# Attention and expert layer on 8 cores: norm weights loaded behind the latents' rows and used in the fourth key step, and 150 in place of 56 warm-up products on TensorE

## The chip, the cores and the metric

One Trainium2 chip, 8 cores on two dies (cores 0 to 3, 4 to 7). Every core runs the same program on its own 128 of 1024 tokens. The time is device microseconds (us) of the slowest core, from one launch.

## What is computed

```python
x = x + xattn(layernorm(x), ctx, Wq, Wk, Wv, Wo, q_norm_w, k_norm_w)
x = x + ffn(layernorm(x), A, B, Wr)
# xattn: kv = concat([context, latents]); q = latents @ Wq (32 heads of 128), k, v = kv @ Wk, kv @ Wv (8 heads)
#        q, k = rms_norm(q) * q_norm_w, rms_norm(k) * k_norm_w; softmax(q k^T / sqrt(128)) v; @ Wo
# ffn:   16 of 64 experts of rank 16 per token, gates by softmax over the top 16 router scores
```

x is (2, 512, 1024), the context (2, 1024, 1024), all in float32. The norm weights are two vectors of 128 numbers.

## The kernel before

Each core makes the keys and values of its batch (1536 rows: 1024 of context and 512 latents) for itself, in tiles of 128 rows. Float32 values are split into a high and a low part of type float32r, and each product is made of three (`three`, L548 to L550). ScalarE makes the high part (`split_hi`, L406), VectorE the low part (`split_lo`, L411).

The order of the work is written out by hand as a list of steps, `STEPS`, and every engine walks through it. For each of two halves of the key heads there are 12 key steps ("K"), 12 value steps ("V") and 48 attention steps ("A"). A key step makes 24 products of 512 columns for one tile of rows. The list of split jobs (`JOBS`) says in which step each piece is split; those of step -1 are done ahead of all steps: the rows of the first tile, four pieces of key weights, the rows of the second tile.

The first 50 us go so. SyncE loads everything that goes into `stage` (6 slots of 512 KB), in the order of the jobs (L472). ScalarE issues two loads that repeat the norm weights (128 numbers, 512 bytes) on all 128 partitions of `wqk`, a part of the tile `den` (L828), then does the jobs of step -1, then issues four loads of the latents' rows, `xr` (L878, 512 KB each). TensorE waits for GpSimd's constants and makes `BUSY_START` products of 128 columns from a tile of ones in 16 bits (`keep_busy`, L541), whose results nobody reads; then it waits for the first split pieces. VectorE does the low parts of step -1, a negative identity (L976) and seven small instructions that make `wn`, the product of both norm weights scaled by its largest entry, and `exp_scale` (L979 to L990). Both are used only later: `wn` in the norm of the queries, in the value steps, and `exp_scale` in the attention steps.

In a key step n VectorE makes the low part of tile n+1's rows, the norm of the keys of step n-1 (L1019), in steps 1, 2, 4 and 6 the statistics of 128 of the latents' rows (L995, after a wait for their load), the sum of squares (L1010), and in the same steps the normalised rows (L1003). ScalarE makes the high part, squares (L873), a 16-bit copy (L906), and issues the transposes that store keys and queries (L865). TensorE turns the normalised rows one step later (L671) and ScalarE stores them (L896, L899). A tile's keys land in one of three banks, so TensorE waits for the norm of three steps before.

Of the kernel before, what the change touches and what calls it, by code (L numbers as in the profile page):

```python
# [20 lines left out]
ALU = mybir.AluOpType  # L21
# [3 lines left out]
P = 128  # L25
# [21 lines left out]
UNIT_SCALE = 16.0  # L47
TINY = 1e-30

BUSY_START, BUSY_NORM = 56, 32  # L50
TAKEN = -3.0e38
E_SLOTS = 3
N_SLOTS = 4
# [24 lines left out]
QUERIES_AT = [("V", n) for n in range(2 * GRP)]  # L78
ROWS_AT = [1, 2, 4, 6]
OWN_AT = 5  # L80
OUT_AT = [8, 9, 10, 11]
SPLIT_AT = [KT - 2, KT + 1, KT + 4, 2 * KT - 3]
W_AT = [KT + 8, KT + 11, 2 * KT + 8, 2 * KT + 11]
# [128 lines left out]
def build(nc, ctx_t, x, w_kv, w_stream, wr_t, q_norm, k_norm, out):  # L212
    x_s = nc.dram_tensor("x_s", (XT, P, PIECE), F32, kind="Internal").ap()
    with ExitStack() as ctx:
# [245 lines left out]
        with nc.Block() as block:  # L460
# [363 lines left out]

            @block.scalar
            def _(act):
                for i, w in enumerate((q_norm, k_norm)):
                    act.dma_start(wqk[:, i, :], w.partition_broadcast(P)).then_inc(s_w, 16)  # L828

                def exponential(i):  # L830
                    act.wait_ge(s_score, i + 1)
                    if i >= E_SLOTS:
# [43 lines left out]
                    split_hi(act, i)  # L876
                for r in range(XT):
                    act.dma_start(xr[:, r, :], x[r]).then_inc(s_x[r], 16)  # L878
                for s, what in enumerate(STEPS):
                    kind, half, n = what  # L880
                    if kind in "KV":
                        first_jobs, jobs = jobs_at(s)
                        for i in first_jobs[:1]:
                            split_hi(act, i)
                        for m in norms_at(s - 2):
                            store_turned(m)
                        for i in first_jobs[1:]:
                            split_hi(act, i)
                        for m in norms_first(s):
                            squares(m)  # L890
                        for i in jobs:
                            split_hi(act, i)
                        if kind == "K" and half == 0 and n - 2 in ROWS_AT:
                            r = ROWS_AT.index(n - 2)
                            act.wait_ge(s_xtr, r + 1)
                            nc.scalar.activation(xr[:, r, :].rearrange("p (e c) -> p e c", e=NE), ps_wo[:, :, :],  # L896
                                                 ACT.Copy).then_inc(s_xev, 1)
                            act.wait_ge(s_xev, r + 1)
                            act.dma_start(x_s[r], xr[:, r, :]).then_inc(s_xs, 16)  # L899
                        for m in norms_at(s - 1):  # L900
                            act.wait_ge(s_kn, m + 1)
                            if m >= N_SLOTS:
                                kq_stored(act, m - N_SLOTS)
                            if NORMS[m][2] and NORMS[m][1:] == ("k", NORMS[m][2], 0):
                                act.wait_ge(s_pv, NORMS[m][2] * TILES)
                            nc.scalar.activation(n16[:, m % N_SLOTS, 0, :], kn[:, m % 2, :], ACT.Copy).then_inc(s_n16h, 1)  # L906
                        if tail_group(what, 1) is not None:
                            out_copy(half * GRP - 1)
                        if tail_group(what, 2) is not None:
                            out_hi(half * GRP - 1)  # L910
                        if kind == "V":
                            act.wait_ge(s_unit, unit("V", half, n) + 1)
                            if half:
                                act.wait_ge(s_pv, half * TILES)
                            elif n == 0:
                                act.wait_ge(s_xs, 16 * XT)
                            nc.scalar.activation(v_hi[:, n, :], ps_s[:, n % 2, :], ACT.Copy).then_inc(s_vhi, 1)
                        for m in norms_last(s):
                            squares(m)
                    else:  # L920
                        i = half * TILES + n
                        exponential(i)
                        if before(what, 1) is not None:
                            out_copy(before(what, 1))
                        prob_hi(i)
                        if before(what, 6) is not None:
                            out_hi(before(what, 6))
                        for i in JOBS_AT.get(s, []):
                            split_hi(act, i)
# [42 lines left out]
            def _(dve):  # L972
                for i in JOBS_AT[-1]:
# [1 line left out]
                dve.wait_ge(s_const, 5)  # L975
                nc.vector.tensor_scalar(minus_ident[:, :], ident[:, :], -1.0, None, ALU.mult).then_inc(s_wn, 1)  # L976

                dve.wait_ge(s_w, 32)
                nc.vector.tensor_tensor(wn[:, :], wqk[:, 0, :], wqk[:, 1, :], ALU.mult).then_inc(s_wn, 1)  # L979
                dve.wait_ge(s_wn, 2)  # L980
                nc.vector.tensor_reduce(wst[:, 0:1], wn[:, :], AX.X, ALU.max, apply_absolute_value=True)\
                    .then_inc(s_wn, 1)
                dve.wait_ge(s_wn, 3)
                nc.vector.tensor_scalar(wst[:, 1:2], wst[:, 0:1], TINY, None, ALU.max).then_inc(s_wn, 1)
                dve.wait_ge(s_wn, 4)
                nc.vector.reciprocal(wst[:, 2:3], wst[:, 1:2]).then_inc(s_wn, 1)
                nc.vector.tensor_scalar(exp_scale[:, :], wst[:, 1:2], float(DH) ** -0.5 / UNIT_SCALE ** 2, None,
                                        ALU.mult).then_inc(s_wn, 1)
                dve.wait_ge(s_wn, 6)
                nc.vector.tensor_scalar(wn[:, :], wn[:, :], wst[:, 2:3], None, ALU.mult).then_inc(s_wn, 1)  # L990
                dve.wait_ge(s_wn, 7)

                def row_stats(rows, n, e):

                    nc.vector.bn_stats(ln_st[:, e, :], rows[:, e * CW:(e + 1) * CW]).then_inc(s_lnst, 1)  # L995
# [4 lines left out]
                def layer_norm(rows, n):  # L1000

                    dve.wait_ge(s_lnr, n + 1)
                    nc.vector.tensor_scalar(rows, rows, ln_mv[:, 0:1], ln_r[:, :], ALU.subtract, ALU.mult)\  # L1003
                        .then_inc(s_xn, 1)
                    dve.wait_ge(s_xn, n + 1)

                def norm_sum(m):

# [74 lines left out]
                for s, what in enumerate(STEPS):  # L1083
                    kind, half, n = what
                    if kind in "KV":
                        first_jobs, jobs = jobs_at(s)
                        for i in first_jobs:
                            split_lo(dve, i)
                        for m in norms_at(s - 1):
                            norm(m)  # L1090
                        if kind == "K" and half == 0 and n in ROWS_AT:
                            r = ROWS_AT.index(n)
                            dve.wait_ge(s_x[r], 16)
                            for e in range(NE):
                                row_stats(xr[:, r, :], r, e)
                        for chunk in chunks_of(what):
                            largest(*chunk)
                        if tail_group(what, 1) is not None:
                            invert(half * GRP - 1)
                        if tail_group(what, 2) is not None:  # L1100
                            out_norm(half * GRP - 1)
                        for m in norms_first(s):
                            norm_sum(m)
                        for i in jobs:
                            split_lo(dve, i)
                        if kind == "V":
                            dve.wait_ge(s_vhi, half * KT + n + 1)
                            nc.vector.tensor_tensor(v_lo[:, n, :], ps_s[:, n % 2, :], v_hi[:, n, :].bitcast(F32),
                                                    ALU.subtract).then_inc(s_vlo, 1)
                        for m in norms_last(s):  # L1110
                            norm_sum(m)
                        if kind == "K" and half == 0 and n in ROWS_AT:
                            layer_norm(xr[:, ROWS_AT.index(n), :], ROWS_AT.index(n))
                        if tail_group(what, 2) is not None:
                            out_lo(half * GRP - 1)
                    else:
                        if n:
                            for chunk in chunks_of(STEPS[s - 1]):
                                largest(*chunk)
                        if before(what, 3) is not None:  # L1120
                            invert(before(what, 3))
                        if before(what, 7) is not None:
                            out_lo(before(what, 7))
                        add_exponentials(half * TILES + n)
                        if before(what, 5) is not None:
                            out_norm(before(what, 5))
                        for i in JOBS_AT.get(s, []):
                            split_lo(dve, i)
# [150 lines left out]
```

## Time and profile before

| | us |
|---|---|
| median of 3 runs | 603.25 |
| the runs | 598.94, 603.25, 657.73 |
| the profiled execution | 599.26 |
| its span on the slowest core (core 3) | 597.5 |
| spans of all cores | 594.0 to 597.5 |
| TensorE busy | 581.1 |
| VectorE, ScalarE, GpSimd busy | 410.5, 333.5, 254.3 |

The span reaches from the first to the last instruction of a core. Times in the rows are us from the span's start; PE is TensorE, PEld its weight load, DVE VectorE, ACT ScalarE, POOL GpSimd, SP SyncE; SPq and ACTq are DMA issues by these engines. L12 is line 12 of the kernel before.

### The profile page before, as it was taken

To read this page: it belongs to the slowest core of one execution; us is meant where nothing else is said; L and a number is where in the kernel's file an instruction comes from. 1 tells how busy PE (TensorE), PEld (TensorE's weight loads), DVE (VectorE), ACT (ScalarE), POOL (GpSimd) and SP (SyncE) were. 2 spreads that over 40 slices of the span, in tenths; PEclk is the share of its full clock that TensorE was granted. 3 is DMA by queue.
4 is the path that set the end of the run, shared out by engine and by line. 5 is a ranking of instruction groups with operands and counts; after the bars stand their busy time and mean duration, and the time that the engine had idled before them with its cause. 6 is when DMAs were issued, how large, how long until landed. Compare 5 with 4: busy or idle time off the path is not lost.

```text
span 597.5 us, 7369 instructions; the slowest of 8 cores (594.0 to 597.5 us)
## 1 busy us (share of the span) xinstructions
PE 581.1 (97%) x2632; PEld 424.9 (71%) x2632; DVE 410.5 (69%) x533; ACT 333.5 (56%) x453; POOL 254.3 (43%) x219
## 2 busy tenths in 40 slices
PE   3999999999999999999999999999999999999997
PEld 3888888888765566556888887888775566555776
DVE  1677666566767788977456456666666778887775
ACT  2445564445427777788354354555417777787552
POOL 0266652222207757565254553222206756567000
PEclk8899999999999999999999999999999999999999
DMA  6998749997730013233449669977730014243651
GB/s 168 336 262 202 199 89 232 233 241 199 209 105 2 0 50 127 97 115 115 143 126 206 170 156 230 251 209 212 208 88 1 2 35 137 75 141 106 194 173 39
DMA packets 56004, 87.91 MB, mean 147 GB/s; under 512 B 36256, under 2 KB 36512, under 8 KB 55968
## 3 DMA queue, kind: packets, MB, share of 16 engines
q1 hardware_dynamic: 20160, 73.41, 40.3%
q10 hardware_dynamic: 35808, 14.03, 13.8%
q8 instruction: 21, 0.34, 0.3%
q14 instruction: 15, 0.12, 0.1%
HBM read 76.41 MB, written 2.62 MB: 132 GB/s over the span
## 4 chain that ended last, share of the span: by engine, by line
PE 81%; DVE 6%; ACT 4%; issue 3%; POOL 3%; DMA 2%; ACTq 0%; SPq 0%; DVEq 0%
PE ps_s L548 11%; PE ps_s L550 11%; PE ps_s L549 11%; PE ps_c L597 3%; PE ps_pv L615 3%; PE ps_wo L548 3%; PE ps_wo L550 3%; PE ps_wo L549 3%; PE ps_s L733 3%; PE ps_pv L613 3%; PE ps_pv L612 3%; PE ps_s L739 3%; PE ps_s L734 3%; PE ps_s L735 3%; PE ps_c L548 2%
## 5 line engine op out<-in xcount | busy, mean ns | idle before, releaser
L530 POOL TENSOR_TENSOR p_lo<-e,p_hi 128x512 fp32r<-128x512 f32 x96 | 129.3, 1351 | 64.6 <-ACT p_hi L845 64.4
L548 PE MATMUL ps_s<-w_hi,kv_hi 128*128 128x512 f32 x320 | 131.2, 410 | 7.3 <-DVE w_lo L411 7.1
L550 PE MATMUL ps_s<-w_hi,kv_lo 128*128 128x512 f32 x320 | 125.8, 393 | 0.0
L549 PE MATMUL ps_s<-w_lo,kv_hi 128*128 128x512 f32 x320 | 125.6, 393 | 0.0
L411 DVE TENSOR_TENSOR s_lo<-stage,s_hi 128x1024 fp32r<-128x1024 f32 x68 | 88.5, 1307 | 47.1 <-ACT s_hi L406 43.9
L406 ACT ACTIVATE s_hi<-stage 128x1024 fp32r<-128x1024 f32 x68 | 71.3, 1055 | 78.2 <-PE ps_pv L550 33.6
L835 ACT ACTIVATE e<-ps_s,exp_scale 128x512 f32<-128x512 f32 x96 | 65.8, 685 | 44.0 <-PE ps_s L739 43.0
L411 DVE TENSOR_TENSOR kv_lo<-stage,kv_hi 128x1024 fp32r<-128x1024 f32 x52 | 65.4, 1258 | 17.6 <-ACT kv_hi L406 16.3
L548 PEld LDWEIGHTS ps_s<-w_hi,kv_hi 128*128 128x128 f32 x320 | 61.1, 191 | 20.0 <-DVE w_lo L411 8.3
L510 POOL TENSOR_TENSOR n<-kn,n 128x512 f16<-128x512 f32 x32 | 44.2, 1380 | 72.8 <-ACT n L906 72.8
L1036 DVE TENSOR_REDUCE mx<-ps_c 128x1 f32<-128x512 f32 x96 | 63.8, 681 | 9.3 <-PE ps_c L597 9.1
L550 PEld LDWEIGHTS ps_s<-w_hi,kv_lo 128*128 128x128 f32 x320 | 60.8, 190 | 13.1
L549 PEld LDWEIGHTS ps_s<-w_lo,kv_hi 128*128 128x128 f32 x320 | 60.9, 190 | 12.3
L517 POOL TENSOR_SCALAR ms<-ss 128x4 f32<-128x4 f32 x32 | 18.0, 563 | 116.1 <-DVE ss L1010 115.6
L845 ACT ACTIVATE p_hi<-e 128x512 fp32r<-128x512 f32 x96 | 60.5, 630 | 2.9
L406 ACT ACTIVATE kv_hi<-stage 128x1024 fp32r<-128x1024 f32 x52 | 54.7, 1052 | 7.1 <-DMA stage<-in_ctx_t 6.4
L1058 DVE TENSOR_TENSOR ps_den<-ps_den,e 128x512 f32<-128x512 f32 x72 | 49.7, 691 | 12.0 <-ACT e L835 11.1
L612 PE MATMUL ps_pv<-p_hi,v_hi 128*128 128x512 f32 x96 | 55.0, 573 | 0.0
L520 POOL TENSOR_TENSOR rk<-ms,minus_half 128x4 f32<-128x4 f32 x32 | 49.7, 1553 | 2.7
L906 ACT ACTIVATE n<-kn 128x512 f16<-128x512 f32 x32 | 20.0, 626 | 51.9 <-DVE kn L1019 42.9
L1010 DVE TENSOR_REDUCE ss<-sq 128x4 f32<-128x512 f32 x32 | 21.7, 679 | 30.2 <-ACT sq L873 30.1
L615 PE MATMUL ps_pv<-p_lo,v_hi 128*128 128x512 f32 x96 | 38.7, 403 | 0.7 <-POOL p_lo L530 0.7
(182 smaller groups left out, 998.4 us busy)
## 6 DMA issues: line engine op xcount, KB each, us to landing
stage<-in_w_stream SPq DMA_DIRECT2D x76, 512.0 KB, 4.2
stage<-in_ctx_t SPq DMA_DIRECT2D x32, 512.0 KB, 6.5
stage<-in_w_kv SPq DMA_DIRECT2D x20, 512.0 KB, 4.0
stage<-x_s SPq DMA_DIRECT2D x12, 512.0 KB, 4.5
xr<-in_x ACTq DMA_DIRECT2D x4, 512.0 KB, 13.2
x_s<-xr ACTq DMA_DIRECT2D x4, 512.0 KB, 3.7
xo<-in_x ACTq DMA_DIRECT2D x1, 512.0 KB, 4.0
out<-y ACTq DMA_DIRECT2D x2, 256.0 KB, 2.1
```

The lines of the kernel that those rows point to most:

```text
L406: nc.scalar.activation(hi, raw_of(i, hi), ACT.Copy).then_inc(s_jhi, 1)
L411: nc.vector.tensor_tensor(lo, raw_of(i, hi), hi.bitcast(F32), ALU.subtract).then_inc(s_jlo, 1)
L520: nc.gpsimd.tensor_tensor(rk[:, m % 2, :], ms[:, m % 2, :], minus_half[:, :], ALU.pow)\
L530: nc.gpsimd.tensor_tensor(p_lo[:, i % 3, :], e32[:, i % E_SLOTS, :], p_hi[:, i % 3, :].bitcast(F32), ALU.subtract).then_inc(s_plo, 1)
L548: nc.tensor.matmul(o, w[0], x[0], start=first, stop=False)
L549: nc.tensor.matmul(o, w[0], x[1], start=False, stop=False)
L550: return nc.tensor.matmul(o, w[1], x[0], start=False, stop=last)
L612: nc.tensor.matmul(ps_pv[:, 0, :], v_hi[:, t, cols], p_hi[:, i % 3, :], start=t == 0, stop=False)
L615: nc.tensor.matmul(ps_pv[:, 0, :], v_hi[:, t, cols], p_lo[:, i % 3, :], start=False, stop=t == KT - 1).then_inc(s_pv, 1)
L835: nc.scalar.activation(e32[:, i % E_SLOTS, :], ps_s[:, i % 2, :], ACT.Exp, scale=exp_scale[:, :])\
L845: nc.scalar.activation(p_hi[:, i % 3, :], e32[:, i % E_SLOTS, :], ACT.Copy).then_inc(s_phi, 1)
L1036: nc.vector.reduce_max(mx[:, h, c:c + 1], chunk_bank(g, e), AX.X).then_inc(s_max, 1)
```

## The change

Three edits. `BUSY_START` is 150 in place of 56. The two loads of the norm weights are issued by ScalarE behind the four loads of the latents' rows, in place of ahead of everything. The seven instructions of VectorE that wait for them go into a function `norm_weights`, which is called at the end of step 3, the fourth key step, in place of ahead of all steps.

```diff
-BUSY_START, BUSY_NORM = 56, 32
+BUSY_START, BUSY_NORM = 150, 32
...
+WEIGHTS_AT = 3
...
             @block.scalar
             def _(act):
-                for i, w in enumerate((q_norm, k_norm)):
-                    act.dma_start(wqk[:, i, :], w.partition_broadcast(P)).then_inc(s_w, 16)
-
...
                 for r in range(XT):
                     act.dma_start(xr[:, r, :], x[r]).then_inc(s_x[r], 16)
+                for i, w in enumerate((q_norm, k_norm)):
+                    act.dma_start(wqk[:, i, :], w.partition_broadcast(P)).then_inc(s_w, 16)
...
                 nc.vector.tensor_scalar(minus_ident[:, :], ident[:, :], -1.0, None, ALU.mult).then_inc(s_wn, 1)
 
-                dve.wait_ge(s_w, 32)
-                nc.vector.tensor_tensor(wn[:, :], wqk[:, 0, :], wqk[:, 1, :], ALU.mult).then_inc(s_wn, 1)
-                dve.wait_ge(s_wn, 2)
...
-                nc.vector.tensor_scalar(wn[:, :], wn[:, :], wst[:, 2:3], None, ALU.mult).then_inc(s_wn, 1)
-                dve.wait_ge(s_wn, 7)
...
+                def norm_weights():
+
+                    dve.wait_ge(s_w, 32)
+                    nc.vector.tensor_tensor(wn[:, :], wqk[:, 0, :], wqk[:, 1, :], ALU.mult).then_inc(s_wn, 1)
+                    dve.wait_ge(s_wn, 2)
...
+                    nc.vector.tensor_scalar(wn[:, :], wn[:, :], wst[:, 2:3], None, ALU.mult).then_inc(s_wn, 1)
+                    dve.wait_ge(s_wn, 7)
...
                         if kind == "K" and half == 0 and n in ROWS_AT:
                             layer_norm(xr[:, ROWS_AT.index(n), :], ROWS_AT.index(n))
+                        if s == WEIGHTS_AT:
+                            norm_weights()
```

## Rows read from the trace of the kernel before

**Rows 1.** Spans and granted clock by core:

```profile
core 3: 597.5 us, clock 0.991
core 4: 594.0 us, clock 0.993
```

**Rows 2.** Timelines of cores 4 and 3: start, duration, first real product, idle before:

```profile
11.89 0.77 PE L548 MATMUL ps_s<-w_hi,kv_hi 128*128 128x512 f32 x1 [4.96 <-DVE w_lo L411]
...
14.74 0.76 PE L548 MATMUL ps_s<-w_hi,kv_hi 128*128 128x512 f32 x1 [7.12 <-DVE w_lo L411]
```

**Rows 3.** Chain that ended last, its longest piece: start, duration:

```profile
1.16 11.10 DMA stage<-in_w_kv
```

**Rows 4.** Windows of core 3, then core 4; last columns clock, DMA share, GB/s:

```profile
6.00:12.00 6.00, 1.61 (x19) 1.44 (x17) 1.23 (x1) 1.06 (x1) 0.00 (x0) 0.87 0.64 185
12.00:18.00 6.00, 3.26 (x8) 2.62 (x9) 3.68 (x3) 4.18 (x4) 0.00 (x0) 0.50 1.02 323
...
6.00:12.00 6.00, 1.04 (x18) 0.89 (x15) 2.45 (x2) 2.11 (x2) 0.00 (x0) 0.75 1.00 324
```

**Rows 5.** Tile den, core 3, the two loads of the norm weights:

```profile
DMA to landing us min/median/max: 7.6/9.4/11.3
```

**Rows 6.** Windows of core 3, PE alone: busy (products touched), clock, DMA, GB/s:

```profile
15.73:20.00 4.27, 4.27 (x12) 0.50 1.02 339
23.31:27.85 4.54, 4.54 (x22) 1.00 0.97 339
```

**Rows 7.** Windows of core 3, all engines, the slice in which the clock fell:

```profile
10.00:11.00 1.00, 0.00 (x0) 0.00 (x0) 0.46 (x1) 0.00 (x0) 0.00 (x0) 0.74 0.58 130
```

**Rows 8.** Timelines of cores 3 and 0, the warm-up products:

```profile
1.84 5.77 PE L541 MATMUL ps_c<-ones 128*128 128x128 f16 x56 [1.84 <-POOL ones L485]
...
1.85 4.71 PE L541 MATMUL ps_c<-ones 128*128 128x128 f16 x56 [1.85 <-POOL ones L485]
```

**Rows 9.** Timeline of core 3, the first tile's last splits:

```profile
18.08 1.23 DVE L411 TENSOR_TENSOR w_lo<-stage,w_hi 128x1024 fp32r<-128x1024 f32 x1 [0.42 <-ACT w_hi L406]
19.89 1.23 DVE L411 TENSOR_TENSOR kv_lo<-stage,kv_hi 128x1024 fp32r<-128x1024 f32 x1 [0.58 <-ACT kv_hi L406]
```

**Rows 10.** Timeline of core 3, third and fourth tile and what they wait for:

```profile
28.52 0.39 PE L548 MATMUL ps_c<-w_hi,kv_hi 128*128 128x512 f32 x1
28.70 1.29 DVE L995 BATCH_NORM_STATS2 ln_st<-xr 128x6 f32<-128x512 f32 x2 [0.96 <-DMA xr<-in_x]
31.18 0.81 DVE L1003 TENSOR_SCALAR xr<-xr,ln_mv,ln_r 128x1024 f32<-128x1024 f32 x1 [0.40 <-POOL ln_r L504]
32.03 1.23 DVE L411 TENSOR_TENSOR kv_lo<-stage,kv_hi 128x1024 fp32r<-128x1024 f32 x1
34.75 0.47 PE L548 MATMUL ps_s<-w_hi,kv_hi 128*128 128x512 f32 x1
```

**Rows 11.** Timeline of core 3, issues of DMAs (start, time of all) and ScalarE behind them:

```profile
2.09 2.65 SPq L472 DMA_DIRECT2D stage<-in_w_kv  x1
...
18.80 2.66 ACTq L878 DMA_DIRECT2D xr<-in_x  x4
23.28 0.60 ACT L873 ACTIVATE sq<-ps_s 128x512 f32<-128x512 f32 x1 [3.42 <-PE ps_s L550]
...
24.86 1.25 DVE L411 TENSOR_TENSOR kv_lo<-stage,kv_hi 128x1024 fp32r<-128x1024 f32 x1 [0.19 <-ACT kv_hi L406]
```

**Rows 12.** Timeline of core 3, norm weight instructions (first, last) and the sixth tile:

```profile
21.17 0.29 DVE L979 TENSOR_TENSOR wn<-den 128x128 f32<-128x128 f32 x1
...
22.25 0.29 DVE L990 TENSOR_SCALAR wn<-wn,wst 128x128 f32<-128x128 f32 x1
...
42.10 1.23 DVE L411 TENSOR_TENSOR kv_lo<-stage,kv_hi 128x1024 fp32r<-128x1024 f32 x1 [0.26 <-ACT kv_hi L406]
...
46.68 0.39 PE L548 MATMUL ps_c<-w_hi,kv_hi 128*128 128x512 f32 x1
```

**Rows 13.** Tile xr, core 3, its loads and stores:

```profile
DMA to landing us min/median/max: 3.5/9.9/15.7
```

More of the change, by code:

```diff
@@ L976, in _ @@
                 nc.vector.tensor_scalar(minus_ident[:, :], ident[:, :], -1.0, None, ALU.mult).then_inc(s_wn, 1)
-                dve.wait_ge(s_w, 32)
-                nc.vector.tensor_tensor(wn[:, :], wqk[:, 0, :], wqk[:, 1, :], ALU.mult).then_inc(s_wn, 1)
-                dve.wait_ge(s_wn, 2)
[L981 to L989, printed above, removed]
-                nc.vector.tensor_scalar(wn[:, :], wn[:, :], wst[:, 2:3], None, ALU.mult).then_inc(s_wn, 1)
-                dve.wait_ge(s_wn, 7)
                 def row_stats(rows, n, e):
@@ L1005, in layer_norm @@
                     dve.wait_ge(s_xn, n + 1)
+                def norm_weights():
+                    dve.wait_ge(s_w, 32)
+                    nc.vector.tensor_tensor(wn[:, :], wqk[:, 0, :], wqk[:, 1, :], ALU.mult).then_inc(s_wn, 1)
+                    dve.wait_ge(s_wn, 2)
+                    nc.vector.tensor_reduce(wst[:, 0:1], wn[:, :], AX.X, ALU.max, apply_absolute_value=True)\
+                        .then_inc(s_wn, 1)
+                    dve.wait_ge(s_wn, 3)
+                    nc.vector.tensor_scalar(wst[:, 1:2], wst[:, 0:1], TINY, None, ALU.max).then_inc(s_wn, 1)
+                    dve.wait_ge(s_wn, 4)
+                    nc.vector.reciprocal(wst[:, 2:3], wst[:, 1:2]).then_inc(s_wn, 1)
+                    nc.vector.tensor_scalar(exp_scale[:, :], wst[:, 1:2], float(DH) ** -0.5 / UNIT_SCALE ** 2, None,
+                                            ALU.mult).then_inc(s_wn, 1)
+                    dve.wait_ge(s_wn, 6)
+                    nc.vector.tensor_scalar(wn[:, :], wn[:, :], wst[:, 2:3], None, ALU.mult).then_inc(s_wn, 1)
+                    dve.wait_ge(s_wn, 7)
                 def norm_sum(m):
```

## The prediction

> **What bounds the kernel now.** I read the busy times first: TensorE is busy for 581.1 of 597.5 us, so the kernel ends when TensorE has done its list, and time is won or lost only where TensorE waits or runs at its lower clock. In the first 47 us the timeline has one long wait: 7.12 us before the first real product, ended by the first split piece of the key weights [rows 2]. The change works on this stretch, so the rest is read there, on core 3, the slowest.
>
> Does time won at the start reach the end? The cores answer it, since each got its first data at another moment. Core 4 began its first real product at 11.89 us and has the shortest span, 594.0; core 3 began at 14.74 and has the longest, 597.5 [rows 1, 2]. 2.85 us at the start are 3.5 us at the end. I count a microsecond there as one at the end.
>
> Two things hold the start back. **The data:** the longest piece of the chain that ended last is 11.10 us of DMA for the first weights [rows 3]. In that time core 3's DMA engines moved 185 GB/s (6 to 12 us), and 323 in the next 6 us; core 4 had 324 already from 6 to 12 [rows 4]. The two broadcast loads of the norm weights, 64 KB each, are in flight then: they landed 7.6 and 11.3 us after issues about 0.45 apart at the very start [rows 5]. **The clock:** from 15.73 to 20.00 TensorE's granted clock is 0.50 and 12 products touch the 4.27 us, two of them begun before: 0.427 us each. From 23.31 to 27.85 it is 1.00 and 22 touch 4.54 us, again two begun before: 0.227 each [rows 6]. That is 1.2 GHz against 2.4. TensorE had been idle from 7.61 to 14.74, and the clock fell in the slice 10 to 11 (mean 0.74) [rows 7]. Before that fall the column shows 1.00, and there I trust the products instead: 56 warm-up products take 5.77 us on core 3, 103 ns each [rows 8], against 107 for a quarter of a slow product's columns and 57 for a quarter of a fast one's. Core 0 needs 4.71: it rose earlier.
>
> **150 warm-up products.** With 107 ns before the rise and 57 behind it, core 3's 55 steps in 5.77 - 0.3 us (the last product's own time) are about 47 slow and 8 quick. 149 steps are then 47 x 0.107 + 102 x 0.057 = 10.8 us, and the last product ends at 12.9. Core 0 comes to 28 slow ones and 11.9. All of it lies in the wait of 7.12 us, so the 94 added products cost nothing while data come after 12.9; if data came at 10, they would cost 2.9. The real products then begin at 2.4 GHz if the clock holds over the gap. On core 3 it fell over 2.4 us after the last warm-up product; the new gap is some 0.4 (12.9 to 13.2, below).
>
> What the clock alone gives back: about 13 products from 14.74 to 20.4 took 0.427 in place of 0.227, 2.6 us. But the first tile is fed piece by piece. Its last weight piece is split at 18.08 + 1.23 = 19.31, six products (1.36) follow, so it could end at 20.67; it ended at 23.07 (28.52, where the third tile begins, less 24 x 0.227). The second tile needs its rows split, 19.89 + 1.23 = 21.12 [rows 9, 10]. The clock gives 23.07 - 21.12 = 1.95 us there.
>
> **The broadcasts leave the start.** What they cost has no row of its own. Lower bound: their 128 KB at 323 GB/s, 0.4 us. Upper bound: they alone keep 6 to 12 us at 185 GB/s; its bytes would take 6 x 185/323 = 3.4, 2.6 us less. Core 4 had 324 GB/s with the same broadcasts, which speaks against the upper end. I take the middle, 1.5 us, and call it D. All that is fed by the start's DMAs comes 1.5 us earlier, the latents' rows too: ScalarE issues them behind its first splits.
>
> The Trainium skill ("DMA: Bandwidth & Descriptors", Specifications) gives 512 bytes as the least size that runs at line rate, and these broadcasts are 512 bytes for each partition. By that page they cost only their bytes, and the time is that of the first rival below. Core 4's rate agrees with it, core 3's does not.
>
> **What is late next**, with D = 1.5. First tile: the data allow 20.67 - 1.5 = 19.2, the warm-up 12.9 + 24 x 0.227 = 18.3; it ends at 19.2. Second: its split is done at 19.6, it ends at 25.1. Third: ends at 30.5. The eight transposes behind it need the latents' first rows normalised, 31.99 - 1.5 = 30.5. The fourth tile needs its own split, which stands on VectorE behind the statistics of those rows, and they waited for a DMA until 28.70: 32.03 + 1.23 - 1.5 = 31.8. It began at 34.75 [rows 10]. So the gain is 34.75 - 31.8 = 3.0 us, or 1.5 + D: it is this wait for the latents' rows that sets it, not the clock.
>
> **The moved issues on ScalarE.** Behind four issues that took 2.66 us from 18.80 stand two more, and behind them the first squares and the third tile's split. Lower bound: nothing, if the queue takes them at once; upper bound 2.65 each, an issue of SyncE in the same stretch. I take the mean of the four just ahead, 0.67, so 1.3 for both. ScalarE is free at 21.46 + 1.3 - 1.5 = 21.3; from the squares to the end of the third tile's split it was 26.11 - 23.28 = 2.8 [rows 11], so that split ends at 24.1 and is needed at 25.1: hidden. Behind them in the same queue stand the transposes of the keys and the stores of rows; the first to wait for a transposed slot is ScalarE four norms later, some 20 us on, which covers the 8 us that two broadcasts can take (rival 2).
>
> **The seven small VectorE instructions** ran from 21.17 to 22.54, 1.4 us, where VectorE waited for the squares of 23.28 anyway: taking them out gives nothing. In the fourth key step they stand just ahead of the sixth tile's split at 42.10, which ended at 43.33 and is needed by that tile's first product at 46.68 [rows 12]: 1.4 fits into 3.35. It costs nothing, if the weights have landed.
>
> **Sum.** 599.26 (the span of 597.5 and 1.76 around it) less 3.0 is 596.3 us. This profiled execution lies 0.3 above the lowest of the three runs shown and 4.0 below their median of 603.25; the forecast is for an execution like it.
>
> **Rivals.** (1) The broadcasts cost only bytes, D = 0.4: gain 1.9, 597.4 us. For it: core 4's 324 GB/s. Against: core 3's 185. (2) The norm weights come late. They stand behind 2 MB of rows, the last issued at about 20.8 (21.46 less one issue) and landed within 15.7, so by 36.5 [rows 13]. If they need another 11.3 us, the longer time of the start, they are there at 47.8 - 1.5 = 46.3; VectorE waits, its chain and the split take 1.4 + 1.23, and the sixth tile begins at 48.9 in place of 46.68: 2.2 us slower than before, 601.5. It is slower from a landing at 44.1 on, and eats into the gain from 41.1. Against: at the start the second landed some 4.15 us after the first (11.3 + 0.45 less 7.6); two such steps put both at 36.5 + 8.3 - 1.5 = 43.3, and by bytes they need 0.4. (3) The issues block ScalarE for 2.65 each: free at 25.3, the third tile's split ends at 28.1 against 28.52, gain 0.4, 598.9; without D it is 1.1 slower. For it: SyncE's issue took that long with three loads of its own and the two broadcasts under way, and here four loads are. Against: those four took 0.67 each. (4) The clock does not hold on the core that counts: only D remains, 597.8. Against: the gap shrinks from 7.12 us to under 2.
>
> **How the numbers follow.** Chances: forecast 0.42; (1) 0.18; (2) 0.15; (3) 0.12; (4) 0.08; small ways to both sides 0.05. The range: the best D gives 599.26 - 4.1 = 595.1, and two of the three runs of one kernel differ by 0.7%, so 592.5 below; above, (2) at 601.5 and one more, 602.5. Faster than before by over 2%, about what a measurement of this kernel can tell from no change, would need 12 us, where the whole wait and slow clock come to under 10: 0.01. Slower by over 2% 0.02, within it 0.97.
>
> **What would show it.** Right: the 150 products end near 12 to 13 us; the clock is 1.00 from the first real product on, at 0.227 spacing; the first weights land 1 to 2 us earlier and the rate from 6 to 12 us is well over 185; short waits ahead of the second and fourth tiles; spans of 594 to 595. Wrong: the warm-up ends later than the first split piece; VectorE waits for a DMA in the fourth key step; ScalarE's six issues take over 5 us; first products still 0.43 apart.

## The result, and the profile after

The kernel with the change takes 602.57 us (median of 23 runs, 600.48 to 679.38), the one before 600.60 (23 runs, 598.64 to 657.73). The ratio is 1.0037, 95% interval 1.0024 to 1.0050: about 2 us slower. The forecast was 3.0 us faster, 596.3. The profiled execution took 601.42. The comparisons leave out the executions in which one die ran at a lower clock; the highest times above are of that kind.

Lines have moved: the warm-up is L542, the three products are L549 to L551, the loads of `xr` L876, of the norm weights L878, the transposes' issue L863, the copy of turned rows L896, the store behind it L899, the seven small instructions L995 to L1006.

The spans, as in [rows 1], have parted:

```profile
core 3: 594.0 us, clock 1.000
core 4: 593.6 us, clock 0.996
...
core 6: 599.5 us, clock 0.997
```

Core 3, the slowest before, is 3.5 us faster. Core 6 had 594.9 and is 4.6 slower. When their tiles begin tells where:

| | core 3 before | core 3 after | core 6 before | core 6 after |
|---|---|---|---|---|
| first real product | 14.74 | 11.60 | 12.99 | 12.72 |
| fourth tile | 34.75 | 29.48 | 32.13 | 29.96 |
| seventh tile | 52.91 | 49.16 | 50.29 | 53.69 |
| span | 597.5 | 594.0 | 594.9 | 599.5 |

Up to the fourth tile both gain, 5.3 and 2.2 us. Then both lose, and what stands at the seventh tile (3.75 ahead, 3.4 behind) stands, to 1.2 us, at the end. On the other cores it holds to 1.75 us. Core 0, the furthest off, waits 1.1 us for normalised rows once more at 63 us.

**The start.** Timeline of core 6 after, the warm-up and the first products (compare [rows 2, 8]); windows of core 6 before, then of core 6 after (columns as in [rows 4]):

```profile
1.84 11.07 PE L542 MATMUL ps_c<-ones 128*128 128x128 f16 x150 [1.84 <-POOL ones L486]
...
7.68 1.23 DVE L412 TENSOR_TENSOR w_lo<-stage,w_hi 128x1024 fp32r<-128x1024 f32 x1 [1.17 <-ACT w_hi L407]
...
12.72 0.48 PE L549 MATMUL ps_s<-w_hi,kv_hi 128*128 128x512 f32 x1
```

```profile
2.00:6.00 4.00, 4.00 (x40) 4.00 (x39) 0.00 (x0) 0.93 (x1) 0.00 (x0) 1.00 0.65 129
6.00:12.00 6.00, 1.49 (x19) 1.31 (x17) 1.60 (x2) 2.25 (x3) 0.00 (x0) 0.85 0.89 280
```

```profile
2.00:6.00 4.00, 4.00 (x40) 4.00 (x39) 0.71 (x1) 1.07 (x2) 0.00 (x0) 1.00 1.01 254
6.00:12.00 6.00, 6.00 (x100) 6.00 (x99) 3.33 (x4) 3.19 (x4) 0.00 (x0) 1.00 1.02 298
```

With the two small loads gone the rate from 2 to 6 us is doubled on this core. The first weight piece is split at 8.91, 3.9 us earlier than on this core before (4.6 on core 3); now the warm-up, over at 12.9, is what the first product waits for. The clock does not fall.

**The stall.** Windows of core 6 before, then after, from 30 to 42 us:

```profile
30.00:36.00 6.00, 6.00 (x32) 5.05 (x31) 5.20 (x9) 3.21 (x4) 3.46 (x5) 1.00 1.16 224
36.00:42.00 6.00, 6.00 (x32) 5.03 (x31) 2.47 (x4) 3.20 (x4) 3.35 (x3) 1.00 1.10 188
```

```profile
30.00:36.00 6.00, 5.69 (x26) 4.37 (x24) 3.05 (x4) 2.07 (x3) 3.47 (x5) 1.00 1.21 72
36.00:42.00 6.00, 3.77 (x15) 3.39 (x16) 2.45 (x9) 3.08 (x4) 2.36 (x3) 0.72 1.13 83
```

The DMA engines are as busy as before (1.21, 1.13) and move a third to a half as much. From 42 to 48 us it is still 116 GB/s, against 330 before. What that holds up, timeline of core 6 after:

```profile
24.86 5.86 ACTq L863 DMA_TRANSPOSE k_t<-n  x1
...
32.69 4.33 ACTq L863 DMA_TRANSPOSE k_t<-n  x1
...
35.70 0.33 SPq L473 DMA_DIRECT2D stage<-in_w_stream  x1
...
37.06 1.02 ACT L896 ACTIVATE xr<-ps_wo 128x1024 f32<-128x1024 f32 x1 [4.23 <-issue]
...
38.23 1.94 PE L672 MATMUL ps_wo<-ident,xr 128*128 128x128 f32 x8 [2.54 <-ACT xr L896]
...
39.82 0.78 PE L549 MATMUL ps_s<-w_hi,kv_hi 128*128 128x512 f32 x1
```

ScalarE sits in the issue of a transpose of the keys, from 32.69 to 37.02. Only then does it copy the rows that TensorE has turned (L896), and the next eight turns need that tile of PSUM: TensorE waits 2.54 us. Its clock falls, the fifth tile begins at half of it (0.78 us for a product in place of 0.39). SyncE issues a load in 0.33 us in the middle of that stretch, so not every issue is held up. Before, the same two issues on this core took 1.98 each and TensorE waited for nothing:

```profile
27.05 1.98 ACTq L865 DMA_TRANSPOSE k_t<-n  x1
...
32.57 1.98 ACTq L865 DMA_TRANSPOSE k_t<-n  x1
```

Over all eight cores the first two transposes' issues took 1.23 to 3.58 us before, 2.1 on average, and 2.37 to 6.69 with the change, 4.4 on average.

**What the weights themselves did.** Timeline of core 6 after, their issues, the first use, and the landing (tile `den`; [rows 5] before):

```profile
17.16 0.45 ACTq L878 DMA_DIRECT2D den<-in_q_norm  x1
...
17.64 0.45 ACTq L878 DMA_DIRECT2D den<-in_k_norm  x1
...
40.26 0.28 DVE L995 TENSOR_TENSOR wn<-den 128x128 f32<-128x128 f32 x1
```

```profile
DMA to landing us min/median/max: 17.7/19.2/20.8
```

They landed by 38.4 us (17.64 + 20.8) and were used at 40.26 with no wait for a DMA.

### The profile page after: what moved, and what is told of

It is laid out like the page before. It is cut to its first block, busy times and chain, and to the rows that moved or that the text cites. A ratio compares the mean times of both kernels' runs of the same rounds, so it can differ in the third digit from the quotient of the medians.

```text
span 599.5 us, 7557 instructions; the slowest of 8 cores (593.6 to 599.5 us)
## 1 busy us (share of the span) xinstructions
PE 586.2 (98%) x2726; PEld 429.1 (72%) x2726; DVE 410.8 (69%) x533; ACT 332.8 (56%) x453; POOL 252.7 (42%) x219
## 4 chain that ended last, share of the span: by engine, by line
PE 74%; DVE 7%; ACT 6%; POOL 5%; issue 4%; ACTq 4%; POOLq 0%; DVEq 0%
PE ps_s L549 9%; PE ps_s L551 9%; PE ps_s L550 9%; PE ps_c L598 3%; PE ps_pv L616 3%; ACTq L863 3%; PE ps_wo L549 3%; PE ps_wo L550 3%; PE ps_wo L551 3%; PE ps_s L734 3%; PE ps_pv L614 3%; PE ps_pv L613 3%; PE ps_s L740 3%; PE ps_s L735 3%; PE ps_s L736 3%
## 5 line engine op out<-in xcount | busy, mean ns | idle before, releaser
L549 PE MATMUL ps_s<-w_hi,kv_hi 128*128 128x512 f32 x320 | 130.6, 408 | 0.6 <-DVE kv_lo L412 0.2
L551 PE MATMUL ps_s<-w_hi,kv_lo 128*128 128x512 f32 x320 | 125.1, 391 | 0.0
L549 PEld LDWEIGHTS ps_s<-w_hi,kv_hi 128*128 128x128 f32 x320 | 60.7, 190 | 13.9 <-DVE w_lo L412 1.6
L551 PEld LDWEIGHTS ps_s<-w_hi,kv_lo 128*128 128x128 f32 x320 | 60.2, 188 | 13.0
L518 POOL TENSOR_SCALAR ms<-ss 128x4 f32<-128x4 f32 x32 | 17.5, 548 | 109.4 <-DVE ss L1012 108.6
L521 POOL TENSOR_TENSOR rk<-ms,minus_half 128x4 f32<-128x4 f32 x32 | 48.1, 1502 | 2.7
```

The lines of the kernel that those rows point to most:

```text
L549: nc.tensor.matmul(o, w[0], x[0], start=first, stop=False)
L551: return nc.tensor.matmul(o, w[1], x[0], start=False, stop=last)
```

## The experiments

Ratios are against the kernel before, measured on the same chip. Experiments 1 to 4 and 9 to 12 ran on one chip in two batches, 5 to 8 on another, for which there is no comparable time of the kernel before: those four have no ratio and are compared with each other. "PE idle" is what TensorE misses of the 20 us from 30 to 50: nothing on any core before, and 0 to 3.2 us with the change (1.2, 3.1, 1.9, 1.4, 0, 2.9, 2.5, 3.2 for cores 0 to 7). The one core with none, core 4, has the shortest span.

### 1 and 2: each half of the change alone

Experiment 1 is the kernel before with the longer warm-up, 2 the changed kernel with the short one.

```diff
-BUSY_START, BUSY_NORM = 56, 32
+BUSY_START, BUSY_NORM = 150, 32
```

> Only the 150 warm-up products; the norm weights stay where they were. Theory A (the broadcasts, now in the queue just ahead of the key transposes, hold up ScalarE's issues): nothing stands ahead of the first transposes but the rows, so TensorE starts at 2.4 GHz, gains 1 to 2 us and keeps it: ratio to before 0.997 to 0.998, first transpose issues of 1.3 to 3.5 us as before. Theory B (TensorE running ahead is what fails: it brings the transposes against a queue still full of rows, whatever stands in it): the transposes come 2 us earlier at an equally full queue, their issues grow to 4 us and more, ratio 1.000 to 1.004.

> Only the move of the norm weights; 56 warm-up products. Theory A: the loss stays, since the broadcasts are still ahead of the transposes: first transpose issues of 4 to 6 us, waits of TensorE for turned rows, ratio 1.002 or more, although data come some 4 us earlier than before. Theory B: with slow first products TensorE is later against the rows than in the change, the waits shrink, ratio 0.995 to 0.999.

Experiment 1: 600.69 us, ratio 1.0009 (0.9996 to 1.0023). Experiment 2: ratio 1.0037 (1.0012 to 1.0062). The loss is the move's. The higher clock did not shorten the kernel, though it was there; window and timeline of core 1 in experiment 1:

```profile
14.00:20.90 6.90, 5.90 (x24) 1.00 1.01 342
```

```profile
14.31 0.39 PE L548 MATMUL ps_s<-w_hi,kv_hi 128*128 128x512 f32 x1
...
15.80 0.50 PE L548 MATMUL ps_s<-w_hi,kv_hi 128*128 128x512 f32 x1 [0.65 <-DVE w_lo L411]
```

TensorE runs at full clock and waits for weight pieces: the second tile begins at 20.95, before at 21.07. On this core the last weight piece was split 2.3 us later than before (19.41 against 17.13), so it does not tell what the clock is worth. Core 3 does; its second tile in experiment 1, then before:

```profile
19.35 0.39 PE L548 MATMUL ps_s<-w_hi,kv_hi 128*128 128x512 f32 x1
```

```profile
23.08 0.39 PE L548 MATMUL ps_s<-w_hi,kv_hi 128*128 128x512 f32 x1
```

Its last weight piece was split at 17.66, before at 19.31 [rows 9]: the tile follows 1.69 us behind it in place of 3.77. Averaged over the cores these are 1.75 and 3.02. The second tile begins 0.9 us earlier on average (the first product 0.3), the seventh 0.8, but the spans end only 0.2 earlier, and the slowest core ends 1.3 later. Where the gain goes is not shown. The first two transposes' issues are longer here (2.9 on average against 2.1), and core 4, whose first product came 2.1 us later than before, idles 0.74 us between 30 and 50.

In experiment 2 the first products begin at 8.99 to 10.41. The clock falls to half on cores 0, 2, 5 and 7 and stays at 1.00 on the other four. The stall is there all the same, on seven of the eight cores, up to 3.6 us idle.

### 3 and 4: no loads, and loads much later

Experiment 3 is the changed kernel without the two loads; GpSimd fills their place with ones, so the norm weights are left out of the computation. Experiment 4 issues them at the end of step 9 and uses them in step 12.

```diff
+                nc.gpsimd.memset(den[:, 0:2 * DH], 1.0).then_inc(s_w, 32)
...
-                for i, w in enumerate((q_norm, k_norm)):
-                    act.dma_start(wqk[:, i, :], w.partition_broadcast(P)).then_inc(s_w, 16)
```

```diff
-WEIGHTS_AT = 3
+WEIGHTS_AT = 12
+LOAD_WEIGHTS_AT = 9
...
+                        if s == LOAD_WEIGHTS_AT:
+                            for i, w in enumerate((q_norm, k_norm)):
+                                act.dma_start(wqk[:, i, :], w.partition_broadcast(P)).then_inc(s_w, 16)
```

> The change with both loads of the norm weights left out: the tile is filled with ones by GpSimd, so the norm weights are left out of the computation. Everything else, the seven instructions in the fourth key step and the 150 products, stays. Theory A: the first transpose's packets start right behind the rows (no 5 to 7 us of broadcasts), its issue takes 2 to 3.5 us, TensorE's waits before 50 us nearly vanish, 594 to 596 us, ratio 0.990 to 0.993. Theory B: no more than 0.5 us better than the change, ratio 1.002 to 1.004.

> The change with the two loads issued at the end of the tenth key step and the seven instructions in the first value step. Theory A: as without the loads, ratio 0.990 to 0.993; the broadcasts then stand in a queue that is empty but for one transpose every 5.5 us. Theory B: ratio 1.002 to 1.004.

Experiment 3: 596.32, ratio 0.9935 (0.9914 to 0.9957), no idle on any core. Experiment 4: 595.97, ratio 0.9930 (0.9913 to 0.9947). Two loads of 64 KB cost 0.65% at the start, 1.0% (6 us) where the change puts them, and nothing that these runs can tell late in the key steps. Experiment 4 beats both kernels.

### 5 and 7: the length of the warm-up with late loads

```diff
-BUSY_START, BUSY_NORM = 150, 32
+BUSY_START, BUSY_NORM = 100, 32
```

> The late weights (loads at the end of the tenth key step) with 100 warm-up products in place of 150. With the loads gone from the start, first split pieces are there at 9.0 to 10.4 us (seen with 56 products), and 150 products end at 11.6 to 12.8. Theory A (the warm-up is now what is late): 100 products end at 8 to 10 us, but the first tile is then fed by its last weight piece at some 14.3 us, so the second tile begins at 16.5 to 17.5 in place of 17.4 to 18.3; 0.5 to 1.5 us less than the late weights with 150: ratio 0.990 to 0.992. Theory B (the latents' rows, landing at 22 us, set the fourth tile, not the start): no gain, ratio 0.993.

> The late weights with 56 warm-up products. What the clock is worth once the broadcasts are gone: first product at 9.0 to 10.4 us but at 1.2 GHz for 4 to 6 us; 24 slow products take 10.2 us, so the second tile begins at 16.6 to 17.7, about where 150 products put it (17.3 to 18.3). Theory A: ratio 0.992 to 0.994, no difference to 150. If the warm-up is what pays: ratio 0.996 or more.

Experiment 4 with 100 products took 597.35 us (595.54 to 598.20), with 56 it took 596.28. With 100 the first product comes at 9.1 to 10.2 us, some 2 earlier than in experiment 4, and 0.6 to 1.9 us of waits for pieces follow between 14 and 30 us. The second tile begins at 17.5 us on average with 56 products, 17.7 with 100 and 17.9 with 150. Neither the clock nor the earlier first product is worth anything that can be told in the time here.

### 6, 8 and 10: the same bytes, but each partition reads a row of its own

The host hands over each vector repeated as a table of 128 rows. Number and size of the pieces that are read are the same; they are no longer one address.

```diff
-                    act.dma_start(wqk[:, i, :], w.partition_broadcast(P)).then_inc(s_w, 16)
+                    act.dma_start(wqk[:, i, :], w).then_inc(s_w, 16)
...
-        "in_q_norm": g["L0_xattn_q_norm_w"],
+        "in_q_norm": np.ascontiguousarray(np.broadcast_to(g["L0_xattn_q_norm_w"], (P, DH))),
```

Experiment 6 does so to the changed kernel, 8 to experiment 1, and 10 to the kernel before with nothing else changed.

> The change, its two loads in the same place and of the same shape (128 rows of 512 bytes), but from a table in which each row is stored on its own, where before all 128 rows read the same 512 bytes. Theory C (reading one address 128 times is slow): the loads take under 2 us and not 5 to 7, the first transpose is issued as without them, ratio 0.993 to 0.995. Theory D (256 more packets ahead of the transposes are the cost, from wherever): ratio 1.002 to 1.004, as the change.

> 150 warm-up products, the norm weights at the start as in the kernel before, but from the table with a row for each partition. Theory C: the loads land by 5 us, the start runs at 250 GB/s and more from 2 to 6 us, the second tile begins at 17.5 to 18.5 and nothing stands ahead of the transposes but the rows: ratio 0.992 to 0.995. Theory D: as with the broadcasts, ratio 1.000 to 1.002.

> The kernel before with one thing altered: both norm weight loads read a table with a row for each partition, in place of the same 512 bytes 128 times. Place, shape, count and the 56 products stay. Theory C (what the loads cost, at the start as behind the rows, is that all packets read one address): first products at 10.5 to 11.5 us in place of 11.9 to 14.8, 6 to 12 us at 280 GB/s or more on all cores, ratio 0.992 to 0.995. Theory D (256 more packets in the way): ratio 0.999 to 1.001.

Experiment 6 took 596.97 us, 8 took 597.04, beside 596.28 and 597.35 of the late loads on that chip. Experiment 10: 596.23, ratio 0.9938 (0.9917 to 0.9959), as good as no loads at all. Windows of core 6 in experiment 6, PE alone, and its first two transposes:

```profile
30.00:36.00 6.00, 6.00 (x32) 1.00 1.15 239
36.00:42.00 6.00, 6.00 (x28) 1.00 0.92 297
```

```profile
24.45 4.54 ACTq L863 DMA_TRANSPOSE k_t<-n  x1
...
31.28 1.25 ACTq L863 DMA_TRANSPOSE k_t<-n  x1
```

The rate is back from 72 and 83 GB/s to 239 and 297, and the second issue takes 1.25 us. Experiment 3, with no such loads, moved 165 and 350 on this core, so a part of the low rate is the transposes' own. The first issue still takes 4.54 (3.67 to 6.86 over the cores). In experiments 3 and 4, with nothing of the weights ahead of it, it took 2.37 to 5.12, so much of it is not the weights'. That it would be short as well was wrong. Five cores lose nothing between 30 and 50 us, three lose 0.1 to 0.9.

At the start, windows of core 3 in experiment 10, and the landing of the loads (before: 109 GB/s from 2 to 6 us, and [rows 4, 5] 185, 7.6 and 11.3):

```profile
2.00:6.00 4.00, 4.00 (x40) 4.00 (x39) 0.39 (x1) 1.97 (x2) 0.00 (x0) 1.00 0.83 260
6.00:12.00 6.00, 3.24 (x23) 2.80 (x22) 3.23 (x3) 2.53 (x3) 0.00 (x0) 0.85 1.01 307
```

```profile
DMA to landing us min/median/max: 4.0/5.4/6.8
```

Core 3's first product comes at 10.26 in place of 14.74.

### 9 and 11: the change again, and with its loads doubled

Experiment 9 is the change unaltered. Experiment 11 adds two more such loads into `rdiag`, where nobody reads them.

```diff
+                for i, w in enumerate((q_norm, k_norm)):
+                    act.dma_start(rdiag[:, i * DH:(i + 1) * DH], w.partition_broadcast(P)).then_inc(s_w, 16)
...
-                    dve.wait_ge(s_w, 32)
+                    dve.wait_ge(s_w, 64)
```

> The change once more, unaltered, as the measure of the other three on this chip. Both theories: ratio to before 1.002 to 1.005.

> The change with the two broadcast loads issued twice, the second time into a tile that nobody reads; VectorE waits for all four. If the broadcasts ahead of the transposes are what costs: another 5 to 7 us of them, ScalarE stuck in the first transpose's issue until 36 us or so, the loss before 50 us grows by 3 to 7 us, ratio 1.008 to 1.015. If the loss has another source: ratio 1.002 to 1.005, as the change.

Experiment 9: ratio 1.0088 (1.0043 to 1.0134). The size is uncertain, the sign is the same. Experiment 11 took 627.79 us. All cores of its profiled execution had a mean clock of about 0.94, so the time is not compared. Its waits can be read. Timeline of core 6:

```profile
31.77 11.67 ACTq L863 DMA_TRANSPOSE k_t<-n  x1
43.49 1.02 ACT L898 ACTIVATE xr<-ps_wo 128x1024 f32<-128x1024 f32 x1 [11.56 <-issue]
...
44.66 1.94 PE L672 MATMUL ps_wo<-ident,xr 128*128 128x128 f32 x8 [9.58 <-ACT xr L898]
```

The same chain, with 9.58 us in place of 2.54; PE idle is 4.3 to 9.6 us over the cores, and core 6 moves 95 GB/s in that stretch. I had expected the first transpose to be the stuck one. It was the second.

### 12: the copy ahead of the transpose

In the changed kernel ScalarE copies the turned rows before it issues the transpose of the same step; the store behind the copy stays where it was.

```diff
+                        if kind == "K" and half == 0 and n - 2 in ROWS_AT:
+                            r = ROWS_AT.index(n - 2)
+                            act.wait_ge(s_xtr, r + 1)
+                            nc.scalar.activation(xr[:, r, :].rearrange("p (e c) -> p e c", e=NE), ps_wo[:, :, :],
+                                                 ACT.Copy).then_inc(s_xev, 1)
```

> The change, but ScalarE copies the turned rows out of the bank ahead of the transpose's issue in the same step, not behind it. The queue, its loads and its transposes stay. Theory E (TensorE's loss is the time that ScalarE, stuck in the issue of the second transpose, doesn't copy the turned rows): the wait of TensorE for turned rows in the fourth tile (1 to 3 us) goes, ratio 0.997 to 1.001. Theory F (the transposes' slots or the rest of ScalarE's work behind the issue are as late): the wait only changes its name, ratio 1.002 to 1.005.

601.54 us, ratio 1.0019 (0.9983 to 1.0054): it can't be told from either. TensorE no longer waits for the copy, but the blocked ScalarE is late with its next work. Timeline of core 5:

```profile
39.38 7.12 ACTq L863 DMA_TRANSPOSE k_t<-n  x1
...
46.55 3.54 ACTq L901 DMA_DIRECT2D x_s<-xr  x1
50.14 0.63 ACT L908 ACTIVATE n<-kn 128x512 f16<-128x512 f32 x1 [9.68 <-issue]
...
53.82 1.97 PE L672 MATMUL ps_wo<-ident,xr 128*128 128x128 f32 x8 [6.10 <-DVE xr L990]
```

The third transpose and the store behind it hold ScalarE until 50.1. VectorE waits for its squares, so the normalised rows are late too, and TensorE waits 6.10 us for them. Three cores of eight lose nothing between 30 and 50 us, five lose 1.1 to 3.1. The wait has changed its name: what is scarce is ScalarE while it issues.

## Why the prediction was wrong

**The step that failed** is "Behind them in the same queue stand the transposes of the keys", cost nothing. It asked who reads a transposed slot (20 us on) and found cover. It did not ask what the issue itself does to its engine. The kernel before had the hint: an issue of SyncE took 2.65 us [rows 11], and the transposes' own issues 1.23 to 2.63 on cores 3 and 6, up to 3.9 on others. In the change they take 5.86 and 4.33 on core 6, ScalarE starts nothing else in that time, and the TensorE turns behind its copy wait 2.54 us. Experiments 3 and 4 remove the stall, 6 leaves 0.9 us of it at most, and 11 makes this wait nearly four times as long. Between fourth and seventh tile core 6 spent 23.73 us in place of 18.16 (from the table): 5.6 us lost, of which 2.54 is this wait, 0.67 a second one for VectorE's rows, and part of the rest the half clock behind the first (0.72 in 36 to 42).

**D was right in kind and too small.** It was 1.5 us with 2.6 as the upper bound; the first weight piece came 3.9 (core 6) and 4.6 us (core 3) earlier. The bound counted the bytes missing from 6 to 12 us only. There was another hole from 2 to 6: 129 GB/s on core 6, against 254 after, and 109 against 231 on core 3. Bounding the cost by bytes (D = 0.4, the first rival) fell too. The fourth tile was forecast at 31.8; it came at 29.48 and 29.96, so the expected gain was there, and more, before the stall took it.

**The Trainium skill's rule** ("DMA: Bandwidth & Descriptors", Specifications), 512 bytes as the least size at line rate, agrees with experiment 10, where 128 pieces of 512 bytes from 128 rows cost nothing that can be told from no loads (0.9938 and 0.9935). It does not carry over to 128 reads of one address: same pieces, same size, 0.6% of the kernel.

**The warm-up** was right: forecast to end at 11.9 to 12.9, it ended at 11.8 to 13.0. (For core 0 the working gives 26 slow products, not 28; the 11.9 goes with 26.) The claim that it hides in the wait was not: with data at 9 to 10.4 us (experiment 2) the added products delay the first one by 2 us or more. Waits for pieces take most of that back: with late loads the second tile begins 0.4 us later with 150 products than with 56.

**The clock** held until the stall (rival 4 fell). Its 1.95 us at core 3's second tile was of the right size: in experiment 1 the tile follows the last weight piece 2.1 us sooner than before. On average over the cores it is 1.3 us, and the kernel's time does not show it (1.0009).

**The issues** of the moved loads took 0.45 each on core 6 and up to 0.75 on others (0.67 assumed, 2.65 in rival 3), hidden as said. **The seven instructions** started without a DMA wait, so rival 2, the one on the slower side, named the wrong victim: the loads came late (17.7 and 20.8 us), but the damage was to those behind them, not to their reader.

**"I count a microsecond there as one at the end"** held per core to 1.75 us when measured at the seventh tile, and not from the fourth. That time won earlier brings the transposes against a fuller queue is a guess. For it: in experiment 1 they start 0.7 us earlier on average and their issues are longer. Against: in the kernel before core 4, with the earliest first transpose (26.19), spent 1.58 and 1.60 us in its first two issues, and core 7, at 28.20, spent 3.58 and 2.89.

## What to carry to other kernels

A small load that repeats one row over all partitions is not small: 128 KB of it slowed all transfers beside it and cost about 4 us of 600 at the start and 6 in the middle. Give it as a table with one row for each partition (0.9938), or issue it where the DMA engines have room (0.9930). When a load is moved behind others in an engine's queue, list every later issue in that queue, and price what the engine itself has to do while one of them can't be taken, not only who reads what it moves. And do not count what a higher clock gives one tile as a gain of the kernel: here it gave 1.3 us at the second tile, and nothing that the time shows.

## What the runs showed of the hardware

**Reads of one address are slow, and slow down the rest.** With the DMA engines fully busy, core 6 moved 72 and 83 GB/s in the two stretches from 30 to 42 us, in which the two loads landed (by 34.9 and 38.4) among the transposes, and 239 and 297 with the same bytes from separate rows. At the start core 3's loads landed 7.6 and 11.3 us after their issue, and 4.0 and 6.8 from separate rows. Why one address is slow inside the memory or the DMA engines is open; no run looked into it.

**A DMA's issue can hold its engine for microseconds.** A transpose's issue took 1.23 us at best, the first two 2.37 to 6.69 in the change, and up to 12.92 with the loads doubled (11.67 on core 6). A plain load that ScalarE issued 7 us ahead of the first took 0.45, and one by SyncE while ScalarE was held 0.33. Whether pieces outstanding or something else decides when it is taken was not separated: that the issue waits for room in the queue is argued from these durations, not shown.
